# Seven products of a zero tile ahead of the first transposes of a two-layer attention kernel

**Profiler page.** One profiled execution on the slowest core, in us unless ns is written; L12 is line 12 of the kernel. 1 busy time (PEld: TensorE's weight loads), 2 busy tenths in 40 slices (PEclk: granted clock), 3 DMA queues, 4 the chain that ended last, 5 costly groups with the idle time before them and its releaser, 6 DMA issues.

```text
span 292.9 us, 4333 instructions
## 1 busy us (share of the span) xinstructions
PE 283.0 (97%) x1582; PEld 239.3 (82%) x1582; DVE 236.9 (81%) x385; ACT 189.7 (65%) x348; POOL 53.8 (18%) x65
## 2 busy tenths in 40 slices
PE   4999999999999999979999999999999999999995
PEld 3678888888888887857888888888888888888895
DVE  3769778888777989999788798998778696877962
ACT  3699686768777656556675764755765665576551
POOL 4234312404214041310202002010000101001000
PEclk9999999999999999999999999999999999999999
DMA  6102212100010101002010010210301111011112
GB/s 182 34 0 65 45 28 48 36 25 14 0 36 3 36 3 37 1 0 38 0 26 13 0 36 4 36 36 4 72 0 38 36 31 43 0 36 38 36 40 70
DMA packets 12388, 8.96 MB, mean 31 GB/s; under 512 B 2448, under 2 KB 11408, under 8 KB 12368
## 3 DMA queue, kind: packets, MB, share of 16 engines
q0 software_dynamic: 1744, 3.97, 7.2%
q1 hardware_dynamic: 10480, 4.66, 6.0%
q10 hardware_dynamic: 144, 0.07, 0.1%
HBM read 6.56 MB, written 2.13 MB: 30 GB/s over the span
## 4 chain that ended last, share of the span: by engine, by line
PE 85%; DVE 9%; ACT 3%; DMA 1%; issue 0%; DVEq 0%; ACTq 0%
PE scores L815 27%; PE y L858 26%; PE pT L833 17%; PE aux L792 7%; PE aux L773 2%; DVE neg_max L686 2%; DVE pT_lo L699 2%; PE aux L769 2%; PE aux L737 1%; DMA x_in<-in_x_dram 1%; PE scores L858 1%; DVE wk_lo L611 1%; ACT probs L496 1%; PE aux L731 1%; PE pT L731 1%; DVE wq_lo L609 1%
## 5 line engine op out<-in xcount | busy, mean ns | idle before, releaser
L686 DVE TENSOR_REDUCE neg_max<-scores 128x1 f32<-128x1024 f32 x64 | 77.9, 1218 | 21.2 <-PE scores L815 21.1
L699 DVE TENSOR_TENSOR pT_lo<-pT,pT_hi 128x512 fp32r<-128x512 f32 x128 | 81.8, 680 | 6.8 <-ACT pT_hi L490 6.6
L490 ACT ACTIVATE pT_hi<-pT 128x512 fp32r<-128x512 f32 x128 | 69.3, 598 | 14.3 <-PE pT L833 14.3
L496 ACT ACTIVATE probs<-scores,neg_max 128x1024 f32<-128x1024 f32 x64 | 72.1, 1127 | 6.8 <-DVE neg_max L686 6.6
L833 PE MATMUL pT<-ident,probs 128*128 128x128 f32 x512 | 66.5, 273 | 0.4 <-DVE pT_lo L699 0.4
L833 PEld LDWEIGHTS pT<-ident,probs 128*128 128x128 f32 x512 | 59.3, 141 | 6.5 <-issue 0.7
L858 PE MATMUL y<-pT_hi,v_hi 128*128 128x512 f32 (+1 forms) x128 | 54.7, 427 | 0.2 <-DVE r_lo L618 0.2
L815 PE MATMUL scores<-k_hi,q_hi 128*128 128x512 f32 x128 | 51.3, 401 | 0.2 <-ACT k_hi L463 0.2
L815 PE MATMUL scores<-k_lo,q_hi 128*128 128x512 f32 x128 | 50.3, 393 | 0.0
L815 PE MATMUL scores<-k_hi,q_lo 128*128 128x512 f32 x128 | 49.9, 390 | 0.0
L858 PE MATMUL y<-pT_lo,v_hi 128*128 128x512 f32 (+1 forms) x128 | 49.3, 385 | 0.0
(11 more groups left out here) (153 smaller groups left out, 298.0 us busy)
## 6 DMA issues: line engine op xcount, KB each, us to landing
inv_all<-inv_rows POOLq DMA_DIRECT2D x15, 256.0 KB, 4.2
x_in<-in_x_dram SPq DMA_DIRECT2D x8, 256.0 KB, 3.8
out_dram<-o_tok SPq DMA_DIRECT2D x7, 256.0 KB, 2.4
out_dram<-o_tok SPq DMA_DIRECT2D x2, 128.0 KB, 1.8
inv_rows<-inv_sum POOLq DMA_DIRECT2D x15, 2.0 KB, 8.3
w_in<-in_L_conv_w_qkv_dram SPq DMA_DIRECT2D x1, 192.0 KB, 3.1
w_in<-in_L_conv_wq_dram ACTq DMA_DIRECT2D x1, 64.0 KB, 2.9
w_in<-in_L_conv_wk_dram SPq DMA_DIRECT2D x1, 64.0 KB, 3.6
```

The lines of the kernel that those rows point to most:

```text
L490: nc.scalar.activation(pT_hi[g % 2][:, PER * half:PER * (half + 1), P * q:P * (q + 1)], pT[half][:], ACT.Copy).then_inc(pT_hi_ready[half], 1)
L496: nc.scalar.activation(probs[n % PBUFS][:], scores[n % 2][:], ACT.Exp, bias=neg_max[:, n:n + 1], accum_out=row_sum[:, n:n + 1]).then_inc(e ...
L686: nc.vector.tensor_reduce(neg_max[:, n:n + 1], scores[n % 2][:], AX.X, ALU.max, negate=True).then_inc(max_ready, 1)
L699: nc.vector.tensor_tensor(pT_lo[g % 2][:, rows, cols], pT[half][:], pT_hi[g % 2][:, rows, cols].bitcast(F32), ALU.subtract).then_inc(pT_lo ...
```

**Old kernel.**

| what | value |
|---|---|
| time, median of 3 runs | 294.81 us (294.71 to 295.0) |
| the profiled execution: time, span | 294.69 us, 292.9 us |
| TensorE busy: matmul, weight load | 283.0 us (97%), 239.3 us (82%) |
| VectorE, ScalarE, GpSimd busy | 236.9 us (81%), 189.7 us (65%), 53.8 us (18%) |
| chain that ended last, shares | TensorE 85%, VectorE 9%, ScalarE 3%, DMA 1% |
| GpSimd's fill of `ident` (L363), the first work of the kernel's own | at 0.80 us, for 0.20 us |
| TensorE's longest wait: the first transposes for the load of the first image | 4.1 us |

**Reference program.**

```python
def layer0(x, t, wq, bq, wk, bk, wv, bv, wp, bp):
    q, k, v = x @ wq + bq, x @ wk + bk, x @ wv + bv
    attn = softmax((q @ k.T) * 128 ** -0.5)          # 1024 x 1024 for each image
    return (attn @ v) @ wp + bp + x

def layer1(x, gamma, beta, w_qkv, b_qkv, scale, w_out, b_out):
    h = group_norm(x, gamma, beta)                   # 32 groups, eps 0.001
    q, v, k = split(h @ w_qkv + b_qkv, 3)
    attn = softmax(scale * (q @ k.T))
    return (attn @ v) @ w_out + b_out + x

out = layer1(layer0(x, ...), ...)
```

**Patch.** VectorE fills a tile of 128 by 128 with zeros as its first instruction. TensorE waits for it, multiplies the tile by itself seven times into the first columns of `scores[0]`, and then goes on as before. Nothing reads these products; the first scores overwrite them.

```diff
+    WARM_UP = 7
...
+        warm = sb("warm", [P, P])
...
+        warm_ready = sem("warm_ready")
...
         @block.vector
         def _(dve):
 
+            nc.vector.memset(warm[:], 0.0).then_inc(warm_ready, 1)
             VAR_STEP = 2
...
+            pe.wait_ge(warm_ready, 1)
+            for _ in range(WARM_UP):
+                nc.tensor.matmul(scores[0][:, :P], warm[:], warm[:], start=True, stop=True)
             pe.wait_ge(ident_ready, 1)
             for use, u in uses(-1, 0):
                 make_aux(use, u)
```

**Outcome.** Change in run time: -0.34%.

The kernel with the change takes 294.11 us (median of 7 runs, 293.97 to 294.31). The kernel before took 295.0 us in the same set (7 runs, 294.67 to 295.36). The ratio is 0.9966, with a 95% interval from 0.9955 to 0.9977: faster by 0.34%; the medians differ by 0.89 us. The profiled execution took 294.15 us, with a span of 292.4 us; that of before took 294.69 us, so the two traces differ by 0.54 us only.

The account below looks back on a forecast made before the run. The prediction took TensorE's own chain of waits as the bound, passing on any gain at the start. Full pace from the third product, held until 6.88 us by VectorE, gains 0.5 us: 294.3 us, range 293.95 to 294.9 us.

Parts of the forecast that it names:

- What is gained at the start arrives at the end: From about 20 us to the end: waits are TensorE's own work without transfers, so the start's gain or loss arrives whole.
- The seven products take 1.7 us and end at 2.9 us: Idle TensorE before the image: seven products at 0.24 us, from about 1.1 to 2.9 us, 1.2 us empty until 4.09 us.
- A gap might leave the pace slow: Empty 1.2 us before the first image: the clock may stay low, 3 times in 10, and the gain is then nil.
- VectorE's residues, from 6.11 us on, are a floor: Third product's weights wait 0.43 us for VectorE's residues, until 6.86 us; transposes and first two products gain nothing.
- The first key eviction comes at about 8.05 us: ScalarE's first key eviction, at 8.58 us before, comes at about 8.05 us; its query eviction ends near 8.0 us.
- The gain is 0.5 us: Faster products from the third on end at 7.96 us against 8.54 us; the 0.5 us gain is passed on by the scores.
- The range: Whole kernel: forecast 294.3 us, range 293.95 to 294.9 us; chances faster 0.36, same 0.55, slower 0.09.
- the slow stretch of the kernel before: Start of the kernel before: TensorE runs at about half speed until some 3.8 us after it began at 4.09 us.

Follow-up runs that it names:

- all eight traces: One profiled execution each: kernel before (twice), fill and wait without products, three products, two late, seven (twice), fourteen; times from 294.15 to 296.28 us.
- the second trace: Profiled execution of the whole change, seven products, run again without an edit: 294.26 us; median of its 12 runs 294.21 us against 294.89 us before.
- the second set: The whole change, seven products, timed again against the kernel before: 294.21 us (12 runs) against 294.89 us (23 runs), ratio 0.9977.
- the second trace of the kernel before: Profiled execution of the kernel before, unchanged and run against itself: 295.32 us; median of its 11 runs also 295.32 us, ratio 1.0004.

**Why the prediction was right in direction and range, and short in size.**

The main cause of the gain: seven zero products, made while TensorE would wait for the first image, bring it to full pace near 5.0 and 6.2 us in the two traces of the kernel with the change. Without them the full pace came at 7.9, 9.5 and 10.0 us, in the midst of the first products of queries and keys (in the last of these the image had landed 0.6 us late). Those products lie on the chain of waits, and they follow each other by 0.43 us at the slow pace and by 0.23 us at the full one. The fill and the wait alone, without the products, took 295.04 us against 295.06 us: nothing. Behind the first row maximum all eight traces take 283.3 to 283.4 us, so the gain is made at the start and kept whole. The Trainium skill ("TensorE: Matmul & The Clock Gate", section "What's actually happening") has the array at 1.2 GHz after idling and at 2.4 GHz after activity. The pace here is near both: 512 columns in 0.43 us are 1.2 a nanosecond, in 0.23 us 2.2. The granted clock does not agree: in these profiles it reads 1.00, the upper level, through the slow stretch as well. So the runs show a slow and a full pace, and that the slow one is a lower clock is not shown.

Point by point:

- *What is gained at the start arrives at the end, as the chain of waits is TensorE's own work from 20 us on.* The outcome is right: the lead of 0.55 us at the first row maximum is one of 0.57 us at the last eviction. The reason is too narrow: in the trace of the kernel before, most of the chain from 105 to 135 us is VectorE's (its maxima, residues and weights of the second layer), with some of ScalarE's. This cost nothing of the lead.
- *The seven products take 1.7 us and end at 2.9 us, with 1.2 us empty behind them, and lie off the path.* Wrong. Each 128 by 128 float32 product goes to TensorE as two passes, so there are 14 passes in 3.35 us, and there is no gap. The price was taken from the transposes, which are one pass each. The transposes begin 0.18 us later than before, and in the first trace of the change the products are on the chain of waits.
- *A gap might leave the pace slow, 3 times in 10.* With seven products there is no gap. Three products with 1.32 us of nothing behind them gave 295.27 us against 295.06 us, and full pace near 8.0 us in the execution that was profiled, so the worry was sound for a shorter fill.
- *VectorE's residues, from 6.11 us on, are a floor that a faster TensorE cannot move; the third product of the queries waits for them.* Right by the numbers, and by its reason in one of two traces. The residues began at 6.07 and 6.12 us with the change, and the third product waited for them until 6.82 and 6.86 us, though the full pace came 1.2 us apart. In the second trace they began right behind the split of the keys' weights, whose load had come as late as before (the split began at 5.47 us, 5.46 us before). In the first the weights came 0.47 us earlier, and VectorE then stood idle for 0.46 us until ScalarE had evicted the first four transposes, which had begun 0.18 us late and run slowly. There TensorE's work set the start of the residues, and a faster TensorE could have moved it. That both waits end near 6.1 us is chance. That any rise ahead of 6.8 us is worth the same is not shown.
- *The first key eviction comes at about 8.05 us.* It came at 8.05 and 8.10 us in the two traces. That the first of these agrees to the digit is in part luck, by the two waits of the point before.
- *The gain is 0.5 us, under 0.2% of the time.* The range held the result, but the size was short: between the medians the gain was 0.89 us in the first set and 0.68 us in the second (ratios of 0.9966 and 0.9977). The term that was mis-sized is the slow stretch of the kernel before. It was read from one execution, of 294.69 us, and there the full pace came early, at 7.9 us. Another execution of the same kernel had it at 9.5 us and took 295.32 us. Against that trace the first trace of the change is 1.17 us shorter, against the first 0.54 us, which is the size that was forecast.

The spread fits this: the kernel before takes from 294.33 to 295.97 us (35 runs) and from 294.19 to 295.58 us (23 runs); with the change it takes from 293.97 to 294.31 us (7 runs) and from 294.12 to 294.51 us (12 runs). The change takes away the slow cases, and the best case moves least: in the second set the slowest execution by 1.07 us and the fastest by 0.07 us, in the first, of 7 runs each, by 1.05 and 0.70 us. That the rise makes the whole spread is shown by the traces for a few executions and argued for the others. The Trainium skill ("TensorE: Matmul & The Clock Gate", section "What's actually happening") reports one kernel with 6, 11 or 14 slow products in different executions. The 7.9 and 9.5 us of two executions of one kernel here agree in that the number varies.

The price of too much was shown with fourteen products: the full pace came near 6.2 us, the first transposes waited until 6.79 us, and the time was 295.91 us against 295.06 us for the kernel before. Two products placed right ahead of the image, without a gap, gave 294.97 against 294.89 us, and three early ones with a gap 295.27 against 295.06 us. So neither a little work early nor a little work late gave a gain that shows, though for the two late products the interval leaves room for 0.44 us. What exactly about the seven brings the rise, their number or their reaching without a break from 1.12 us to the image, stays open: no run kept the number and broke the stretch.

**What to carry to other kernels.**

Where TensorE waits at the start for its first operands, products of a constant tile that hold it up to the moment when they land, and not beyond, can put the slow pace into time that is lost anyway; here seven did, and fourteen held the image up and cost more than they gave. Look first for what the next engines wait for, since that bounds the gain, and look in more than one trace, since here it was a load in one and an eviction in the other. Read the slow stretch from several executions, for its end moves: here by 1.6 us between two of one kernel. Count passes and not calls when such a fill is priced.

**What the runs showed of the hardware that was not expected.**

- A float32 product of 128 by 128 shows as two weight loads and two matmuls, 0.22 to 0.24 us apart at the slow pace: 14 rows for 7 products, 28 for 14.
- The granted clock does not show the slow pace at the start. In the second trace of the kernel before, TensorE's products are 0.43 us apart from 8 to 9 us at a granted clock of 1.00, the upper level, while it falls to 0.50, the lower one, at the end of the span, when TensorE has stopped. By stretch: its length, busy time of PE, PEld, DVE, ACT and POOL, granted clock, DMA share and rate:

```profile
8.00:9.00 1.00, 1.00 (x4) 0.81 (x3) 0.63 (x1) 0.41 (x2) 1.00 (x2) 1.00 0.39 49
...
293.00:293.60 0.60, 0.00 (x0) 0.00 (x0) 0.00 (x0) 0.00 (x0) 0.00 (x0) 0.50 0.00 0
```

- The rise does not come at a fixed moment after the work begins: with zero products from 1.12 us on, it came near 5.0 us in one execution and near 6.2 us in two others, one of these with fourteen products.
